# The causal mask of every second score tile moves from a TensorE product into VectorE's row maximum

### What is the reference?

```python
q, k, v = (to_heads(q), to_heads(k), to_heads(v))          # 16 heads of width 16
dots = jnp.einsum('bhid,bhjd->bhij', q, k) * scale          # 512 x 1024 per head
mask = j_idx > i_idx + mem_len                              # mem_len = 512
dots = jnp.where(mask[None, None], -jnp.inf, dots)
attn = jax.nn.softmax(dots, axis=-1)
out = jnp.einsum('bhij,bhjd->bhid', attn, v)
```

### What does the change do?

The mask constant becomes 1024 columns wide, with its 128 triangular columns at the right end. Row tiles with an odd number (those of 768 and 1024 keys) get no mask product; VectorE adds the mask's last `c` columns to the scores, negates, writes them back to the slot and accumulates the minimum. Even tiles (640 and 896 keys) keep the product and the plain reduction.

```diff
+def masked_late(n):
+    return n % 2 == 1
...
-            maskb = sb1("maskb", [P, P], BF16)
+            maskb = sb1("maskb", [P, J], BF16)
...
-            maskf = shared[:, 6016:6144]
+            maskf = shared[:, 6144 - J:6144]
...
-                    dve.tensor_reduce(rowmax[:, h // HG, t, h % HG:h % HG + 1], s[:, 0:N + P * (t + 1)], AX.X,
-                                      ALU.max, negate=True).then_inc(d_done, 1)
+                    c, dst = N + P * (t + 1), rowmax[:, h // HG, t, h % HG:h % HG + 1]
+                    if masked_late(n):
+                        dve.tensor_tensor_reduce(s[:, 0:c], s[:, 0:c], maskb[:, J - c:J], -1.0, BIG, ALU.add, ALU.min,
+                                                 dst).then_inc(d_done, 1)
+                    else:
+                        dve.tensor_reduce(dst, s[:, 0:c], AX.X, ALU.max, negate=True).then_inc(d_done, 1)
...
-                    pe.matmul(s[:, N:c + P], q, ks[0:SK, h, N:c + P], start=True, stop=False)
-                    pe.matmul(s[:, c:c + P], identb[:, :], maskb[:, :], start=False, stop=True).then_inc(d_full, 1)
+                    last = masked_late(n)
+                    mm = pe.matmul(s[:, N:c + P], q, ks[0:SK, h, N:c + P], start=True, stop=last)
+                    if not last:
+                        mm = pe.matmul(s[:, c:c + P], identb[:, :], maskb[:, J - P:J], start=False, stop=True)
+                    mm.then_inc(d_full, 1)
...
-    mask = np.where(np.arange(P)[None, :] > np.arange(P)[:, None], np.float32(-BIG), np.float32(0))
+    mask = np.where(np.arange(J)[None, :] - (J - P) > np.arange(P)[:, None], np.float32(-BIG), np.float32(0))
```

### What did one profiled run look like?

One profiled execution on the slowest core, in us unless ns is written; L12 is line 12 of the kernel. 1 busy time (PEld: TensorE's weight loads), 2 busy tenths in 40 slices (PEclk: granted clock), 3 DMA queues, 4 the chain that ended last, 5 costly groups with the idle time before them and its releaser, 6 DMA issues. The chain is left out here.

```text
span 1360.4 us, 22972 instructions
## 1 busy us (share of the span) xinstructions
PE 1213.7 (89%) x8307; PEld 637.8 (47%) x8307; DVE 869.5 (64%) x1371; ACT 707.2 (52%) x1490; POOL 530.2 (39%) x864
## 2 busy tenths in 40 slices
PE   6699998998899999989999998989987899958998
PEld 5234354334435433543443354344323566637887
DVE  4776676776687777768777776777713233325776
ACT  3065655664565656556555655656650354424553
POOL 2413001433135142413424242342441676657771
PEclk9589899998999999999999999999879899978999
DMA  3881755636055233505423450542030998843552
GB/s 112 104 256 27 149 123 184 131 51 199 1 73 102 76 48 59 144 1 71 98 82 44 62 144 2 71 91 74 13 128 31 362 287 262 260 151 105 178 179 86
DMA packets 125327, 157.16 MB, mean 116 GB/s; under 512 B 13248, under 2 KB 105888, under 8 KB 124704
## 3 DMA queue, kind: packets, MB, share of 16 engines
q1 hardware_dynamic: 115184, 129.47, 39.2%
q0 software_dynamic: 9216, 25.18, 6.5%
q10 hardware_dynamic: 816, 1.05, 0.2%
HBM read 59.31 MB, written 58.33 MB: 86 GB/s over the span
## 5 line engine op out<-in xcount | busy, mean ns | idle before, releaser
L661 ACT ACTIVATE shared<-ps_a 128x512 f32<-128x512 f32 (+1 forms) x1020 | 457.9, 521 | 243.3 <-PE ps_a L1064 238.0
L782 DVE TENSOR_REDUCE rowmax<-ps_d 128x1 f32<-128x640 f32 (+3 forms) x512 | 506.3, 1019 | 108.5 <-PE ps_d L1045 102.5
L1064 PE MATMUL ps_a<-qs,ks 98*128 98x512 bf16 (+1 forms) x1020 | 282.8, 351 | 11.5 <-DMA qs<-mrow 5.7
L1042 PE MATMUL ps_d<-ks,qs 96*128 96x512 bf16 x512 | 205.6, 402 | 57.2 <-DVE rowmax L782 41.2
L1082 PE MATMUL ps_o<-shared,v_sb 128*17 128x512 f32 (+3 forms) x2048 | 235.4, 529 | 8.3 <-ACT pv_sb L717 4.7
L1064 PEld LDWEIGHTS ps_a<-qs,ks 98*128 98x128 bf16 x1020 | 78.6, 99 | 218.9 <-ACT shared L661 131.4
L1044 PE MATMUL ps_d<-ks,qs 96*128 96x128 bf16 (+3 forms) x512 | 159.5, 312 | 0.0
L594 POOL TENSOR_TENSOR carrier_p<-half 128x1 f32<-128x1 f32 x128 | 25.1, 196 | 334.4 <-ACT shared L661 334.4
L1045 PE MATMUL ps_d<-maskb,identb 128*128 128x128 bf16 x512 | 116.3, 227 | 0.0
L603 POOL TENSOR_TENSOR work<-rest,work 128x1024 bf16<-128x1024 f32 x24 | 51.1, 2130 | 162.9 <-DVE work L818 162.9
L1420 DVE COPY o_out<-ps 128x512 f32<-128x512 f32 (+1 forms) x71 | 48.8, 688 | 101.1 <-PE ps L1472 94.7
(11 more groups left out here) (172 smaller groups left out, 1674.0 us busy)
## 6 DMA issues: line engine op xcount, KB each, us to landing
ks<-work SPq DMA_DIRECT2D x192, 128.0 KB, 4.6
sorted_in<-zeros SPq DMA_DIRECT2D x8, 2304.0 KB, 11.1
y_in<-sorted_in SPq DMA_DIRECT2D x70, 256.0 KB, 4.0
sorted_out<-o_out SPq DMA_DIRECT2D x70, 256.0 KB, 4.3
qs<-work SPq DMA_DIRECT2D x192, 64.0 KB, 4.3
work<-in_x_dram SPq DMA_DIRECT2D x8, 512.0 KB, 6.2
ctx_in<-in_ctx_dram SPq DMA_DIRECT2D x8, 512.0 KB, 6.2
res<-in_x_dram SPq DMA_DIRECT2D x8, 512.0 KB, 5.3
```

The costliest lines, as they stand in the source:

```text
L661: act.activation(probs[:, u % 3, h, c:N], a_slot(own, ("e", u, h))[:, c:N], ACT.Exp, scale=SCALE1).then_inc(a_done, 1)
L782: dve.tensor_reduce(rowmax[:, h // HG, t, h % HG:h % HG + 1], s[:, 0:N + P * (t + 1)], AX.X, ALU.max, negate=True).then_inc(d_done, 1)
L1042: pe.matmul(s[:, 0:N], q, ks[0:SK, h, 0:N], start=True, stop=True)
L1064: pe.matmul(s[:, c:N], ks[0:SK + 2, HG * g + h, tiles(jt)], qs[0:SK + 2, HG * g + h, c:N], start=True, stop=True).then_inc(a_full, 1)
```

### How long did it take before?

| what | before |
|---|---|
| median of 3 runs (lowest to highest) | 1362.95 us (1353.64 to 1367.82) |
| profiled execution: time, span | 1362.39 us, 1360.4 us |
| mean granted TensorE clock | 0.953 |
| TensorE busy (matmul records) | 1213.7 us (89%) |
| VectorE busy | 869.5 us (64%) |
| ScalarE busy | 707.2 us (52%) |
| GpSimd busy | 530.2 us (39%) |

### Faster or slower?

Slower: a run takes 0.54% more time than it did.

| | median of 20 runs | lowest to highest |
|---|---|---|
| before | 1364.78 us | 1353.64 to 1372.77 |
| after | 1371.47 us | 1367.39 to 1374.72 |

The ratio after to before is 1.0054, 95% interval 1.0039 to 1.0070: a small slowdown, where a small gain was forecast. The profiled execution of after took 1373.72 us, its span is 1371.8 us, its mean granted clock 0.946 (before 0.953). TensorE's busy time fell only from 1213.7 to 1211.9 us; VectorE's rose from 869.5 to 881.2 us.

The account below looks back on a forecast made before the run. The prediction took TensorE to set the pace, with VectorE ending its score-buffer waits in only part of the tiles. It summed 1363 - 10 (mask products removed) + 3 (VectorE's output and mask load) to about 1355 us, range 1338 to 1378.

Parts of the forecast that it names:

- 3 us for the rest: Added time: 2 us exposed of 13 us for VectorE's accumulated output, and under 1 us for loading the wider mask.
- the upper end: Range end of 1378 us; the slow-side case was a fused VectorE operation slower by 0.2 us, near 1385 us.
- a term put at nothing: TensorE's clock: busy 133.39 of 145 us at full clock in steady batches; no clock change in the sum.
- TensorE time that is taken out should mostly come back: Removing 256 of 512 mask products: 60 to 80% of 14 us, 8 to 11 us, should reach the end.
- The 14 us: TensorE time of the 256 removed mask products at about 0.055 us each; outer bound 38 us at 0.15 each.
- streaming should cost nothing, the accumulated output some 50 ns, of which 2 us are exposed: VectorE's 256 fused reductions: no streaming cost; a guessed 50 ns each for the output, 13 us, a fifth exposed.
- The prediction's rival: Fused operation 0.2 us slower: VectorE gets 51 us more, score ring waits, near 1385 us; slower by over 1%: 0.24.

### Why was the prediction wrong?

It forecast 1355 us, a gain of 10 us from TensorE less 3 us for the rest (which makes 1356); the change measured 1371.47 us against 1364.78, ratio 1.0054. That this still lies in the stated range of 1338 to 1378 us is luck: the upper end was drawn for a slow operation on VectorE, and not for what happened.

**The main cause is TensorE's clock, and it was not in the sum.** The prediction read full clock in a stretch of the kernel before and carried it over to the changed one: a term put at nothing without a reason. Near the end of batches 1 to 6 (counted from 0) TensorE waits about 2.2 us for VectorE, before and after alike (in batch 2 of after the clock had fallen just ahead of that wait). Before, the products behind that wait ran at full clock in batches 3 to 6; with the 256 mask products gone the clock fell to half there, and the last quarter of each of these batches took 26.2 to 27.1 us instead of 24.9 to 25.1. With the products put back by a block of zeros, and everything else as in the changed kernel, the clock fell near the end of one of the six batches; with neither the products nor VectorE's fused operation (mask and row maximum in one) it fell in all six. So it is the missing products that let it fall.

A filler in that wait tests the cost: seven products of 512 columns by zeros, added to one score tile in six batches. It brought the changed kernel from 1371.47 to 1358.08 us, ratio to before 0.9962, although it only adds work. The same filler in the kernel before moved it to 0.9990 (0.9974 to 1.0006), so it acts through the clock and not through the order of the tiles. The runs agree: the granted clock was 0.941 to 0.948 in all 20 runs of after, 0.951 to 0.959 in the 12 with the filler, and 0.951 to 0.962 in 29 runs of before. From the ratios, the filler gives back 1.0054 - 0.9962 = 0.92%, about 12.6 us, which is taken here as the cost of the clock. In one trace of each, 9.8 us of it lie in the last quarters of batches 1 to 6 (159.1 us together without filler, 149.3 with it); where the rest lies is not shown.

The Trainium skill, page "TensorE: Matmul & The Clock Gate", section "What's actually happening", says that the throttled state is the default and that activity releases it. The traces agree: less work on TensorE, and a lower clock at the same stall. The Trainium skill, same page, section "Terms", puts the penalty at the throttled time times the share of the clock that is missing in it, which over a window is its length times one less its mean clock. For the last quarter of batch 4 that gives (1 - 0.93) x 26.2 = 1.8 us, and for that of batch 5, at 0.87 over 27.1 us, 3.5 us, both estimates by that page. Measured were 1.5 and 2.4 us, against the 24.7 us that this quarter takes in the filled kernel at full clock. Both lie below the page's figure, and the measurement decides.

**The step "TensorE time that is taken out should mostly come back": half of it did, with the clock held.** The 14 us rested on the distance of 0.05 us between two starts. The Trainium skill, same page, section "Back-to-back issue gap", gives the columns over 2.4 GHz plus 2.5 ns at full clock for the gap of an isolated product, an estimate of 56 ns for 128 columns; the trace agrees with its 0.05 us. Without mask products on the odd tiles and without the fused operation, filler in, the kernel took 0.9939 of before, and before with filler 0.9990: 0.51%, 7.0 us, come back, where 8 to 11 were expected. At full clock a batch fell from 119.5 to 118.6 us, 0.9 us for 32 products of 0.055 us, which are 1.8. The rest seems to turn into waits of TensorE's weight loads for ScalarE. This line (waits: waiter, releaser, us in total, times, longest) is the one of before in the first three groups of batch 4, 544.2 to 638.8 us:

```profile
PEld ps_a L1064 <- ACT shared L661: 11.5, 20, 0.9
```

and this the one of after in the same groups, 548.0 to 642.6 us:

```profile
PEld ps_a L1076 <- ACT shared L666: 13.5, 26, 0.8
```

2.0 us more of waiting stand against 24 products less, 1.3 us. Without the fused operation, filler in, these waits are 13.6 us in batch 5, so the operation does not make them. That ScalarE takes the rest is read from these waits, not tested by a run.

**The step "streaming should cost nothing, the accumulated output some 50 ns, of which 2 us are exposed" was nearly right.** The operation takes 1227 ns for 1024 columns, the reduction took 1218. The output is a second instruction; this timeline of VectorE in the changed kernel shows it:

```profile
503.26 0.95 DVE L789 CUSTOM_DVE_ANT_0 ps_d<-ps_d,maskb 128x768 f32<-128x768 f32 x1
504.14 0.14 DVE L789 DVE_READ_ACCUMULATOR2_ANT rowmax<- 128x1 f32 x1
504.14 1.08 DVE L792 TENSOR_REDUCE rowmax<-ps_d 128x1 f32<-128x896 f32 x1
```

The next reduction starts with the read, so VectorE loses hardly anything; but the slot is handed back at the read's end, 504.28, or 1.02 us after the start, where the plain reduction of 768 columns took 0.95. The Trainium skill, page "VectorE: DVE Perf Modes", section "Two Vector instructions with no wait between them", counts such an operation as two, the main one and an accumulator read; the trace agrees, with 256 reads of 141 ns. In the end the operation costs about 3 us with the clock held (0.9962 less 0.9939) and about 5 us where the clock falls (1.0054 less 1.0017); the runs do not tell these two sizes apart.

**The prediction's rival, a fused operation 0.2 us slower that would put the kernel near 1385 us, named the wrong engine.** The operation is 0.07 us later at handing back the slot. Taking it out alone left the kernel at 1366.25 us, ratio 1.0017 to before.

The sum by the runs: -7.0 us for the products, +3 us for the fused operation, +12.6 us for the clock, less some 1.4 us that the filler gives back in the kernel before itself, makes about +7 us; measured were +6.7. These terms chain the ratios of the same runs, so that the sum closes is no test of them.

What stays open: in the profiled execution of after some 5 of its 11 us over before lie behind the attention stage, where the code is the same (from the last copy of the row maxima, at 991.7 us, to the end 380.1 us, against 375.0 before and 375.5 with filler in the changed kernel, and 373.9 to 376.9 in all other traces). The granted clock was no lower there (0.94 against 0.93). It is one execution, and no run isolates it.

### What carries over to other kernels?

Before work is taken off TensorE, look for the stalls that it already has and at the granted clock behind each of them: products that seem superfluous may be what keeps the clock up there, and their loss is paid by the products just behind the stall (here 1.05 us became 1.91). Where the clock falls behind a stall that another engine causes, a few products by zeros can be added to an open accumulation inside the stall; here, where their tile was not wanted yet, they cost nothing (24.9 us a group with and without them at full clock). Count a freed 128-column product by the distance to the next start, not by its record of 0.22 us, and do not expect all of it back: here it was half.

### What did the runs show of the hardware that was not expected?

- The clock behind the same 2.2 us stall stayed full in batches 3 to 6 in both traces of before and was low near the end of all four in after. In batch 1 it fell in before too. With the products back by zeros it fell in one of batches 1 to 6, and the runs spread over 15 us: such a kernel stands near the edge.
- Adding 42 products of 512 columns made the changed kernel 13.4 us faster (1371.47 to 1358.08 us).
- VectorE's accumulator read starts together with the next operation (both at 504.14 us), so its 141 ns delay the signal, not the engine.
